# Token chunks of 124 instead of 106 in a convolution, attention and routing kernel, with x read a second time channels first and relu on ScalarE

## The chip, the core and the metric

The kernel runs on one core of one Trainium2 chip. The metric is device time in microseconds (us), from one launch to its end. The core has five engines that work at once, each through its own list of instructions in order: TensorE (PE in the profile; its weight loads are PEld), VectorE (DVE), ScalarE (ACT), GpSimd (POOL) and SyncE (SP), which here issues the transfers. They wait for each other through semaphores.

## What is computed

The reference, cut to what matters, for x of 16 sequences x 750 steps x 64 channels:

```python
# tokens: convolution over 9 steps, 64 -> 128 channels, 742 tokens a sequence
wsq   = sliding sum over 9 steps of sum(x*x, channels)
scale = where(sqrt(wsq) < 1, 1, 1 / (sqrt(wsq) + 1e-7))
h = relu(tanh(conv(x, kernel) * scale) + bias)
# gated delta attention, one state of 128 x 128 per sequence
q, k, v = silu(causal 4-tap convolution of linear(layernorm(h)));  q, k normalised
alpha, beta = sigmoid(linear(...)); gate = silu(linear(...))
for t: St = a*(St - b*(St k) k^T) + b * v k^T;  o_t = St q_t
h = h + linear(rmsnorm(o) * gate)
# mixture of 8 experts; each takes its best 1024 of the 11872 tokens
logits = layernorm(h) @ Wr; softmax over tokens; top 1024 per expert
out = h + scatter_add(weight * (gelu(x W1 + b1) W2 + b2))
```

## The kernel before, in words

There are two phases. `tokens_phase` does all up to the expert logits; `experts_phase` selects the tokens and runs the experts. The token phase cuts each sequence of 742 tokens into 7 chunks of T = 106. One unit of work, a "half" h, is one chunk of Q = 4 sequences; 16 sequences and 7 chunks make HALVES = 28 of them, taken in turn by two sets of buffers and PSUM banks (q = 0 and 1). A half passes five stages, one in each of five successive slots: window norm and convolution (in slot s = h), projections and keys (s - 1), the system of the delta rule and its inverse (s - 2), solution, output and state (s - 3), second layer norm and routing (s - 4). So SLOTS = HALVES + 4 = 32 slots run, and in the middle each slot does one stage of each of five halves.

The order inside a slot is written out by hand for each engine, as a list of lines such as

```python
for s in range(SLOTS):
    at(products_kq, s - 2)
    at(lambda h: invert_xy(h, 5), s - 3)
```

An instruction that waits holds up all that stands behind it on its engine, SP included: SP's list holds the loads, the stores and the round trip of the 16 x 16 diagonal blocks through a scratch tensor in memory (`zone`), by which VectorE inverts the blocks of all sequences at once.

The names that the prediction uses: `turn_x` (L434) transposes x on TensorE and `take_x` copies it out as xT for `convolve` (L451); `cut_tokens` (L1342) is the relu, on GpSimd. The inverse grows by merges: at level 4 and 5 `invert_p` makes P = inv x ua, ScalarE copies it to SBUF (`take_p`), `invert_xy` (L569 and L411) multiplies it on both sides, VectorE merges it (`merge_inv`, L1033); `invert_p_last` and `invert_y_last` are the last level. `products_kk` and `products_kq` are key-key and key-query products, `turn_v` the transposed values, `turn_inverse` (L550) the transposed block inverse, copied by `take_inverse`, `turn_x2` (L628) the transposed second norm, made by `norm_h2` (L833). ScalarE changes its function table four times in a slot (L854, L872, L876, L878) between a set with exp and ln and a set with silu and tanh. The nine causal taps of VectorE stand at L977.

Of the kernel before, what the change touches and what calls it, by code (L numbers as in the profile page):

```python
# [21 lines left out]
B, LX, CIN = 16, 750, 64  # L22
TAPS, F = 9, 128
L = LX - TAPS + 1
T = 106
CH = L // T
XR = T + TAPS - 2
XS = XR + 1
Q = 4
# [9 lines left out]
SIDE = 112  # L39
BS = 16  # L40
NB = SIDE // BS
HW = 64
GROUPS = B * CH
assert CH * T == L and B * E == 128


IDENT, TRI_LE, TRI_GT, BAND = 0, 128, 128 + T, 128 + 2 * T
CENTRE = BAND + T
# [18 lines left out]
def constants():  # L67
# [5 lines left out]
    c[:, BAND:BAND + T] = ((i >= j) & (i < j + TAPS))[:, :T]  # L73
    c[:, CENTRE:CENTRE + 128] = (i == j) - 1.0 / F
# [24 lines left out]
def tower(nc, x, consts, vecs, rows, wconv, wlin, wab, bab, wr, w1, b1, w2, b2, slots, out, x2_rows, logits, zone, ranks):  # L99
# [4 lines left out]
    with ctx:  # L104
# [3 lines left out]
        tokens_phase(nc, banks, cst, wr_sb, x, consts, vecs, rows, wconv, wlin, wab, bab, wr, out, x2_rows,  # L108
# [5 lines left out]
def tokens_phase(nc, banks, cst, wr_sb, x, consts, vecs, rows, wconv, wlin, wab, bab, wr, out, x2_rows,  # L114
                 logits, zone, f32, i32, ACT, X):
    ctx = ExitStack()
    with ctx:
# [20 lines left out]
        xin = pair("xin", [XS, Q, 2 * CIN])  # L138
        xsq = pair("xsq", [XS, Q, CIN])
        ssq = pair("ssq", [XS, Q])  # L140
# [51 lines left out]
        for names in ("xin_loaded", "xsq_done", "ssq_done", "xT_ready wsum_ready conv_ready xnT_ready",  # L192
                      "wmax_done wroot_done weps_done wrec_done wcol_done",
                      "xT_done tanh_done bias_done relu_done xstat_done xmom_done xeps_done xroot_done xshift_done "
# [61 lines left out]
        NW = 10  # L256
        x_t = x.rearrange("b t c -> t b c")
        out_t = out.rearrange("b t f -> t b f")
# [40 lines left out]
        with nc.Block() as block:  # L299

            @block.sync
            def _(sp):
                wait, wait_prev = waiter(sp), waiter_prev(sp)

                def load(h):
                    q, n, o, ch = part(h)
                    wait_prev("xsq_done", h)
                    wait_prev("xT_ready", h)
                    for s in range(2):
                        sp.dma_start(xin[q][0:XS - s, :, s * CIN:(s + 1) * CIN],  # L310
                                     x_t[bass.ds(ch * T + s, XS - s), bass.ds(o * 2 * Q + q * Q, Q), :])\
                            .then_inc(S["xin_loaded"][q], 16)

                def zero(q):
                    sp.wait_ge(S["st_done"][q], 1)
                    sp.dma_start(zone[q, :, :].rearrange("k x -> (k x)").rearrange("(p x) -> p x", p=112),
                                 st[q][0:112, 0:128]).then_inc(S["zone_in"][q], 16)
# [39 lines left out]
                def store_logits(h):  # L357
                    q, n, o, ch = part(h)
                    wait("lg_done", h)
                    sp.dma_start(logits[:, bass.ds(o * 2 * Q + q * Q, Q), bass.ds(ch * T, T)],  # L360
# [1628 lines left out]
```

## Time and profile before

| | |
|---|---|
| three runs | 1325.48, 1330.32, 1333.56 us; median 1330.32 |
| profiled execution | 1332.53 us, of which the span from first to last instruction is 1330.7 |
| busy: PE, PEld | 1039.3 us (78%), 836.4 us (63%) |
| busy: DVE, ACT, POOL | 844.6 us (63%), 755.4 us (57%), 714.3 us (54%) |
| mean granted TensorE clock | 0.882 of full speed |
| moved by DMA | 42.87 MB in 115064 packets |

Busy is the time in which an engine works on at least one instruction; matmuls are pipelined and their ends modelled, so a new group starts on PE about 0.16 us ahead of the modelled end of the one before. The shares are means over stages with different limits, so the rows below go by stretch.

### The profile page before, as it was taken

The numbers are of one execution on the slowest core, as the hardware profiler recorded it, in microseconds if no ns is written. First come the engines' busy times: TensorE is split into PE (matmuls) and PEld (weight loads), VectorE is DVE, ScalarE is ACT, GpSimd is POOL, SyncE is SP. The second block draws the span as 40 slices with busy tenths as digits, with TensorE's granted clock in tenths as the row PEclk, the third lists the DMA queues.
The fourth block names the chain that finished last, engine by engine and source line by source line (L and its number), as shares of the span: only waits on it lengthen the run. The fifth ranks groups of instructions, "written<-read, shape, count | busy, mean of one in ns | idle before, by whom it ended". The sixth has DMA issues, their size and how long they took to land. (4 is left out here: it accounts for less than half of the span.)

```text
span 1330.7 us, 22819 instructions
## 1 busy us (share of the span) xinstructions
PE 1039.3 (78%) x7382; PEld 836.4 (63%) x7382; DVE 844.6 (63%) x2822; ACT 755.4 (57%) x1971; POOL 714.3 (54%) x816
## 2 busy tenths in 40 slices
PE   2689998998999999999999899898761113888983
PEld 2467777777777777777777777777641112565552
DVE  2357778778778888888787777877324874233120
ACT  2556777777777777777777777776341001433431
POOL 0455665656655666566565566664110005678875
PEclk9769999999999999999999999997655555888887
DMA  3000111111111111111111111110002001334332
GB/s 89 0 13 15 28 27 31 31 28 28 28 28 28 31 30 29 28 29 28 27 31 30 28 28 27 27 28 21 19 17 71 0 1 48 56 60 76 59 55 26
DMA packets 115064, 42.87 MB, mean 32 GB/s; under 512 B 70516, under 2 KB 112404, under 8 KB 114948
## 3 DMA queue, kind: packets, MB, share of 16 engines
q1 hardware_dynamic: 102772, 32.85, 10.3%
q0 software_dynamic: 11264, 8.40, 4.7%
q8 instruction: 59, 0.97, 0.3%
q14 instruction: 57, 0.47, 0.1%
q10 hardware_dynamic: 912, 0.19, 0.1%
HBM read 23.00 MB, written 18.40 MB: 31 GB/s over the span
## 5 line engine op out<-in xcount | busy, mean ns | idle before, releaser
L977 DVE SCALAR_TENSOR_TENSOR act<-lin,vec,act 128x424 f32<-128x424 f32 x252 | 199.5, 792 | 5.0
L451 PE MATMUL bank<-conv_w,xT 128*106 128x128 f32 (+1 forms) x1120 | 163.5, 289 | 0.0
L451 PEld LDWEIGHTS bank<-conv_w,xT 128*106 128x106 f32 (+1 forms) x1120 | 133.0, 172 | 27.1 <-issue 0.5
L1928 POOL DMA_INDIRECT xs<-x_rows,idx x64 | 62.6, 979 | 136.2 <-DVE idx L1877 117.0
L411 PE MATMUL bank<-inv,ua 106*106 106x64 f32 (+1 forms) x672 | 76.0, 259 | 58.8 <-DVE inv L1033 35.1
L1938 POOL DMA_INDIRECT out<-y,idx x64 | 100.7, 1573 | 32.3 <-issue 18.3
L411 PEld LDWEIGHTS bank<-inv,ua 106*106 106x106 f32 (+1 forms) x672 | 63.8, 162 | 74.2 <-DVE inv L1033 44.5
L1408 POOL TENSOR_SCALAR act<-lin,vec 128x424 f32<-128x424 f32 x84 | 72.9, 873 | 17.1 <-PE bank L411 9.7
L1681 PE MATMUL bank<-xsT,w1s 128*128 128x512 f32 x128 | 77.3, 746 | 3.8 <-ACT hid L1736 3.8
L1898 DVE TENSOR_TENSOR y<-bank,b2s 128x512 f32<-128x512 f32 x16 | 11.1, 692 | 106.7 <-PE bank L1690 94.1
L1456 POOL TENSOR_TENSOR ue<-u,dec 106x512 f32<-106x512 f32 x28 | 32.3, 1153 | 83.5 <-DVE u L1190 83.5
L411 PE MATMUL bank<-invT,ps 106*106 106x64 f32 (+1 forms) x672 | 73.2, 256 | 1.5 <-ACT ps L678 0.5
L411 PEld LDWEIGHTS bank<-invT,ps 106*106 106x106 f32 (+1 forms) x672 | 65.1, 168 | 7.2 <-ACT ps L678 6.8
L678 ACT ACTIVATE lin<-bank,vec 128x424 f32<-128x424 f32 x84 | 50.8, 604 | 32.2 <-PE bank L465 32.2
L1316 POOL TENSOR_TENSOR xsq<-xin 114x256 f32<-114x256 f32 x28 | 17.6, 629 | 95.3 <-DMA xin<-in_x 92.9
L678 ACT ACTIVATE ps<-bank 106x256 f32<-106x256 f32 (+1 forms) x84 | 32.0, 381 | 64.4 <-PE bank L411 63.8
L1719 ACT ACTIVATE found<-bank 128x432 f32<-128x432 f32 x16 | 7.6, 528 | 106.3 <-PE bank L1651 106.3
L833 ACT ACTIVATE x2N<-h2N,hshift,hroot 106x128 f32<-106x128 f32 x112 | 46.1, 482 | 38.2 <-DVE hshift L937 38.1
L411 PE MATMUL bank<-st,act 128*106 128x128 f32 x448 | 64.1, 289 | 1.7 <-DVE pt L1018 1.7
L411 PEld LDWEIGHTS bank<-st,act 128*106 128x106 f32 x448 | 56.8, 181 | 13.4 <-issue 9.2
L1388 POOL TENSOR_SCALAR kcut<-ksq 106x4 f32<-106x4 f32 x28 | 6.7, 240 | 101.2 <-ACT bank L782 101.2
L1690 PEld LDWEIGHTS bank<-w2s,hid 128*128 128x128 f32 x512 | 58.4, 192 | 3.8 <-issue 3.8
(236 smaller groups left out, 3054.3 us busy)
## 6 DMA issues: line engine op xcount, KB each, us to landing
x_rows<-x2N SPq DMA_DIRECT2D x28, 212.0 KB
out<-h2N SPq DMA_DIRECT2D x28, 212.0 KB
xin<-in_x SPq DMA_DIRECT2D x28, 114.0 KB
xin<-in_x SPq DMA_DIRECT2D x28, 113.0 KB
ub<-zone SPq DMA_DIRECT2D x28, 112.0 KB
zone<-ua SPq DMA_DIRECT2D x168, 4.0 KB
w1s<-in_w SPq DMA_DIRECT2D x8, 256.0 KB, 2.9
w2s<-in_w SPq DMA_DIRECT2D x8, 256.0 KB, 3.5
```

Source lines behind the costliest of these rows:

```text
L411: m = nc.tensor.matmul(dst(i), lhs(i), rhs_(i), start=True, stop=True)
L451: m = nc.tensor.matmul(pD(q, 0, i), xT[q][p0:128, i, tap:tap + T], conv_w[p0:128, k, :], start=(k == 0), stop=(k == 4))
L678: nc.scalar.activation(dst, src, fn, **kw).then_inc(S[done][q], 1)
L833: by_sequence("x2_done", q, lambda i: nc.scalar.activation(x2N[q][:, i, :], h2N[q][:, i, :], ACT.Identity, bias=hshift[q][:, i:i + 1], sca ...
L977: inc(nc.vector.scalar_tensor_tensor(tiles(act[j][q]), lin[j][q][:, :, k:k + T], v(V_CW + DW * j + k), tiles(act[j][q]), ALU.mult, ALU.add ...
L1316: inc(nc.gpsimd.tensor_tensor(xsq[q][:, :, :], xin[q][:, :, 0:CIN], xin[q][:, :, 0:CIN], ALU.mult), "xsq_done", q)
L1408: inc(nc.gpsimd.tensor_scalar(tiles(act[j][q]), lin[j][q][:, :, 0:T], v(V_CW + DW * j), v(V_CB + j), ALU.mult, ALU.add), "tap0_done", q)
L1456: inc(nc.gpsimd.tensor_tensor(tiles(ue[q], 128), tiles(u[q], 128), along(tiles(dec[q])[:, :, T - 1], 128), ALU.mult), "ue_done", q)
L1681: nc.tensor.matmul(banks[2 + f % 2][:, :], w1s[j][:, f * 128:(f + 1) * 128], xsT[j][:, h * 512:(h + 1) * 512], start=True, stop=True)\
L1690: m = nc.tensor.matmul(banks[4 + h][:, g * 128:(g + 1) * 128], hid[h * FC + f][:, g * 128:(g + 1) * 128], w2s[j][:, f, :], start=(f == 0), ...
L1928: nc.gpsimd.indirect_dma_start(xs[e % RING][:, g, :], None, x2_rows, bass.IndirectOffsetOnAxis(idx[:, e, g:g + 1], 0)).then_inc(gathered[e ...
L1938: nc.gpsimd.indirect_dma_start(rows, bass.IndirectOffsetOnAxis(idx[:, e, HALF_T * h + g:HALF_T * h + g + 1], 0), y[e % 2][h][:, g, :], Non ...
```

## The change

T becomes 124, so a sequence takes CH = 6 chunks, the last with LAST = 122 real tokens and two padded ones: 24 halves, 28 slots. x is padded in memory to 752 steps and given a second time with the channels first (`in_xt`), from which SP loads xT directly; `turn_x` and `take_x` go. The row-wise load brings 124 rows of x and, apart, the 8 steps that overhang each sequence's chunk (`xov`), whose squares enter the window sum through a second matmul. `cut_tokens` moves from GpSimd to ScalarE. The five orders are written anew; a table load is issued only where the set changes. The expert phase keeps its lists of 106 tokens (TE).

```diff
-T = 106
-CH = L // T
+T = 124
+CH = -(-L // T)
+LAST = L - (CH - 1) * T
+OVER = TAPS - 1
+LP = CH * T + OVER
-SIDE = 112
+SIDE = 128
...
                 def load(h):
                     wait_prev("xsq_done", h)
-                    wait_prev("xT_ready", h)
+                    sp.dma_start(xin[q][:, :, :], x_t[bass.ds(ch * T, T), bass.ds(o * 2 * Q + q * Q, Q), :])
+                    sp.dma_start(xov[q][:, :], x[bass.ds(o * 2 * Q + q * Q, Q), bass.ds(ch * T + T, OVER), :])
+                def load_turned(h):
+                    wait_prev("conv_ready", h)
                     for s in range(2):
-                        sp.dma_start(xin[q][0:XS - s, :, s * CIN:(s + 1) * CIN],
-                                     x_t[bass.ds(ch * T + s, XS - s), bass.ds(o * 2 * Q + q * Q, Q), :])
+                        sp.dma_start(xT[q][64 * s:64 * s + 64, :, :],
+                                     x_c[:, bass.ds(o * 2 * Q + q * Q, Q), bass.ds(ch * T + s, XR)])
...
-                def turn_x(h):
-                    for i in range(Q):
-                        m = nc.tensor.transpose(bank(q, 0)[:, i * XR:(i + 1) * XR], xin[q][0:XR, i, :], ...)
                 def window(h):
+                    wait_prev("rhs_done", h)
+                    nc.tensor.matmul(bank(q, 1)[0:T, 0:Q], c(BAND, T, T), ssq[q][:, :], start=True, stop=False)
+                    nc.tensor.matmul(bank(q, 1)[0:T, 0:Q], c(BAND_OVER, Q * OVER, T), ovsq[q][:, :],
+                                     start=False, stop=True)
                 def convolve(h):
-                    wait("xT_done", h)
+                    pe.wait_ge(S["xT_loaded"][q], 32 * n + 32)
...
+                def cut_tokens(h):                                    # ScalarE
+                    wait("bias_done", h)
+                    act_("relu_done", q, hN[q][:, :, :], th[q][:, :, :], ACT.Relu)
...
-                def cut_tokens(h):                                    # GpSimd
-                    inc(nc.gpsimd.tensor_scalar(hN[q][:, :, :], th[q][:, :, :], 0.0, 0.0, ALU.max, ALU.add), ...)
...
                     at(products_kq, s - 2)
-                    at(lambda h: invert_xy(h, 5), s - 3)
+                    at(invert_p_last, s - 3)
                     at(turn_v, s - 2)
+                    at(turn_x2, s - 4)
...
                     at(lambda h: invert_p(h, 5), s - 2)
+                    at(lambda h: invert_xy(h, 5), s - 2)
```

On TensorE, where one slot passes into the next, the order before was this (`ps0,invT0` and `invT0,ps0` are `invert_xy` at levels 4, then 5; `act01,act11` is `products_kq`; `cst,act21` is `turn_v`):

```order
L569 MATMUL bank3<-ps0,invT0 106x64 x4
L411 MATMUL bank3<-invT0,ps0 106x64 x4
L411 MATMUL bank2<-inv0,ua0 106x64 x4
L411 MATMUL bank5<-act01,act11 106x106 x4
L569 MATMUL bank3<-ps0,invT0 106x64 x4
L411 MATMUL bank3<-invT0,ps0 106x64 x4
L411 MATMUL bank4<-cst,act21 106x128 x4
L411 MATMUL bank2<-inv0,ua0 42x64 x4
L411 MATMUL bank5<-st1,act11 106x128 x4
L411 MATMUL bank3<-invT0,ps0 64x42 x4
L628 MATMUL bank6<-cst,x2N1 128x106 x4
```

The same place now (`act10` is `products_kk`, `act00,act10` is `products_kq`):

```order
L590 MATMUL bank7<-ps1,invT1 124x64 x4
L438 MATMUL bank7<-invT1,ps1 124x64 x4
L438 MATMUL bank0<-act10 124x124 x4
L438 MATMUL bank6<-inv1,ua1 124x64 x4
L590 MATMUL bank7<-ps1,invT1 124x64 x4
L438 MATMUL bank7<-invT1,ps1 124x64 x4
L438 MATMUL bank1<-act00,act10 124x124 x4
L438 MATMUL bank6<-inv1,ua1 60x64 x4
L438 MATMUL bank0<-cst,act20 124x128 x4
L649 MATMUL bank2<-cst,x2N0 128x124 x4
L438 MATMUL bank7<-invT1,ps1 64x60 x4
L438 MATMUL bank1<-st0,act10 124x128 x4
```

`products_kk` now stands between the level-4 product and the next `invert_p`, level 5 follows its `invert_p` at once, `products_kq` stands behind it, and `turn_x2` comes three groups earlier.

On ScalarE, from the exponential of the running decays to the second norm, before:

```order
L678 ACTIVATE eg<-bank 128x8
L878 ACT_TABLE_LOAD
L678 ACTIVATE kN<-bank 106x512
L678 ACTIVATE inv<-bank 106x4x106
L782 ACTIVATE bank,ksq<-bank 106x128 x4
L678 ACTIVATE ps<-bank 106x16x16
L698 ACTIVATE th<-bank,wcol 106x128 x4
L789 ACTIVATE bank,qsq<-bank 106x128 x4
L678 ACTIVATE ps<-bank 106x8x32
L678 ACTIVATE act<-act 128x424
L854 ACT_TABLE_LOAD
L833 ACTIVATE x2N<-h2N,hshift,hroot 106x128 x4
```

And now:

```order
L698 ACTIVATE kN<-bank 124x512
L698 ACTIVATE eg<-bank 128x8
L877 ACT_TABLE_LOAD
L698 ACTIVATE ps<-bank 124x16x16
L803 ACTIVATE bank,ksq<-bank 124x128 x4
L712 ACTIVATE th<-bank,wcol 124x128 x4
L698 ACTIVATE ps<-bank 124x8x32
L810 ACTIVATE bank,qsq<-bank 124x128 x4
L698 ACTIVATE act<-act 128x496
L877 ACT_TABLE_LOAD
L698 ACTIVATE hN<-th 124x512
L854 ACTIVATE x2N<-h2N,hshift,hroot 124x128 x4
```

The table load now stands directly ahead of the level-4 copy `ps`, the level-5 copy stands ahead of the query squares, and the relu (`hN`) stands between the other load and the second norm.

On SP, one slot before:

```order
L326 DMA zone<-ua 16x4x16 x6
L326 DMA zone<-ua 10x4x16
L335 DMA ub<-zone 112x1x256
L310 DMA xin<-in_x 114x4x64
L310 DMA xin<-in_x 113x4x64
L366 DMA x_rows<-x2N 106x4x128
L343 DMA zone<-own 28x4x32
L346 DMA zone<-nb 28x8x8
L360 DMA logits<-lg 8x4x106
L353 DMA diag<-zone 106x4x16
L372 DMA out<-h2N 106x4x128
```

And now:

```order
L397 DMA out<-h2N 124x4x128
L325 DMA xin<-in_x 124x4x64
L327 DMA xov<-in_x 32x1x64
L350 DMA zone<-ua 16x4x16 x7
L350 DMA zone<-ua 12x4x16
L359 DMA ub<-zone 128x1x256
L390 DMA x_rows<-x2N 124x4x128
L384 DMA logits<-lg 8x4x124
L334 DMA xT<-in_xt 64x4x131 x2
L367 DMA zone<-own 32x4x32
L370 DMA zone<-nb 32x8x8
L377 DMA diag<-zone 124x4x16
```

The store of h2 and the load of x now stand ahead of the write of the system and the read of its blocks, and the load of xT behind the logits' store.

## Rows read from the trace of the kernel before

**Rows 1.** Windows by stage: length, busy per engine (instructions), PE clock, DMA share, GB/s

```profile
0.00:26.50 26.50, 1.50 (x6) 1.09 (x6) 6.58 (x46) 3.11 (x3) 1.11 (x11) 1.00 0.39 108
26.50:118.00 91.50, 70.89 (x398) 54.54 (x398) 43.94 (x136) 49.67 (x126) 41.51 (x50) 0.78 0.05 11
118.00:883.10 765.10, 697.61 (x5522) 579.83 (x5521) 608.16 (x1996) 564.69 (x1587) 472.70 (x583) 1.00 0.12 28
883.10:1006.70 123.60, 88.19 (x520) 74.70 (x518) 58.08 (x195) 63.62 (x151) 35.67 (x46) 0.68 0.08 21
1006.70:1330.70 324.00, 181.09 (x942) 126.20 (x942) 127.88 (x451) 74.28 (x106) 163.29 (x128) 0.71 0.27 45
```

**Rows 2.** Source view of the convolution's line: ns min/median/max, first and last start

```profile
L451 PE MATMUL bank<-conv_w,xT x1120: 268/273/544, 26.5 to 888.6; 128*106 128x128 f32 x150, 64*106 64x128 f32 x37
```

**Rows 3.** Window of one slot, from one convolution's start to the next one's

```profile
500.40:532.19 31.79, 28.95 (x233) 24.05 (x231) 25.39 (x85) 23.57 (x67) 19.10 (x24) 1.00 0.13 29
```

**Rows 4.** Timeline, PE: start, length, idle ahead of it and its releaser

```profile
509.31 0.96 PE L411 MATMUL bank<-inv,ua 106*106 106x64 f32 x8 [0.86 <-ACT inv L678]
...
513.43 0.96 PE L411 MATMUL bank<-inv,ua 106*106 106x64 f32 x8 [0.53 <-DVE inv L1033]
514.23 0.94 PE L411 MATMUL bank<-act 128*106 128x106 f32 x8
515.01 0.88 PE L569 MATMUL bank<-ps,invT 106*106 106x64 f32 x8
515.72 0.91 PE L411 MATMUL bank<-invT,ps 106*106 106x64 f32 x8
...
518.33 0.64 PE L411 MATMUL bank<-inv,ua 64*42 64x64 f32 x8 [0.78 <-DVE inv L1033]
...
522.88 0.58 PE L459 MATMUL bank<-cst,xN 106*128 106x106 f32 x4 [0.63 <-ACT xN L705]
523.30 1.04 PE L411 MATMUL bank<-u,pt 106*106 106x128 f32 x8
524.18 0.88 PE L465 MATMUL bank<-xn,lin_w 128*128 128x424 f32 x2
...
527.95 0.55 PE L434 MATMUL bank<-cst,xin 113*128 113x113 f32 x4
```

**Rows 5.** Timeline, ACT and SP's queue: the same columns

```profile
506.75 0.18 ACT L678 ACTIVATE eg<-bank 128x8 f32<-128x8 f32 x1 [1.13 <-PE bank L503]
506.95 1.28 ACT L878 ACT_TABLE_LOAD   x1
508.24 0.60 ACT L678 ACTIVATE kN<-bank 106x512 f32<-106x512 f32 x1
...
511.58 0.30 ACT L789 ACTIVATE bank<-bank 106x128 f32<-106x128 f32 x1
...
512.55 3.05 SPq L326 DMA_DIRECT2D zone<-ua  x7
512.62 0.21 ACT L789 ACTIVATION_READ_ACCUMULATOR bank<-bank 106x1 f32 x1
514.43 0.38 ACT L678 ACTIVATE ps<-bank 106x256 f32<-106x256 f32 x1 [1.60 <-PE bank L411]
514.71 0.55 ACT L678 ACTIVATE act<-act 128x424 f32<-128x424 f32 x1
...
517.96 1.65 ACT L833 ACTIVATE x2N<-h2N,hshift,hroot 106x128 f32<-106x128 f32 x4 [1.40 <-DVE hshift L937]
```

**Rows 6.** Tile view of hN: the relu on GpSimd

```profile
L1342 POOL TENSOR_SCALAR hN<-th x28: 1927/1937/1946, 36.7 to 897.1; 106x512 f32<-106x512 f32 x28
```

**Rows 7.** Tile view of xin: issues of its loads, first and last start

```profile
L310 SPq DMA_DIRECT2D xin<-in_x x56: 228/457/6492, 15.5 to 869.7; - x56
```

**Rows 8.** Windows with the 113-row load's packets, then the 106-row store's; columns of rows 1

```profile
520.50:525.00 4.50, 3.87 (x32) 3.17 (x31) 3.95 (x13) 2.84 (x8) 1.38 (x3) 1.00 0.08 18
526.50:529.50 3.00, 3.00 (x19) 1.80 (x18) 2.86 (x12) 1.99 (x7) 2.05 (x4) 1.00 0.14 41
```

More of the change, by code:

```diff
@@ L96, in constants, with tower @@
     return c
-def tower(nc, x, consts, vecs, rows, wconv, wlin, wab, bab, wr, w1, b1, w2, b2, slots, out, x2_rows, logits, zone, ranks):
+def tower(nc, x, x_turned, consts, vecs, row_bias, wconv, wlin, wab, bab, wr, w1, b1, w2, b2, slots, out, x2_rows, logits, zone, ranks):
     f32, bf16, i32, u32 = mybir.dt.float32, mybir.dt.bfloat16, mybir.dt.int32, mybir.dt.uint32
@@ L365, in store_x2 @@
                     wait("x2_done", h)
[L366 removed]
+                    sp.dma_start(x2_t[bass.ds(ch * T, rows(ch)), bass.ds(o * 2 * Q + q * Q, Q), :],
+                                 x2N[q][0:rows(ch), :, :])\
                         .then_inc(S["x2_stored"][q], 16)
@@ L678, in act_ @@
                     nc.scalar.activation(dst, src, fn, **kw).then_inc(S[done][q], 1)
-                def take_x(h):
-                    q, n, _, _ = part(h)
-                    wait("xT_ready", h)
-                    act_("xT_done", q, xT[q][:, :, :],
-                         bank(q, 0)[:, 0:Q * XR].rearrange("p (i t) -> p i t", i=Q), ACT.Copy)
                 def by_sequence(done, q, work):
@@ L848, in _, with table @@
                 sc.wait_ge(weights_loaded, 16 * NW)
+                loaded = [SILU_SET]
                 nc.scalar.preload_act_table_set(SILU_SET)
+                def table(name, s, behind):
+                    if loaded[-1] != name and any(0 <= s - k < HALVES for k in behind):
+                        loaded.append(name)
+                        nc.scalar.preload_act_table_set(name)
                 sc.wait_ge(cleared, 11)
                 for s in range(SLOTS):
-                    at(lambda h: take_p(h, 5), s - 3)
                     at(lambda h: silu(h, 2), s - 2)
-                    nc.scalar.preload_act_table_set(LOG_SET)
+                    table(LOG_SET, s, [1])
+                    at(cut_tokens, s - 1)
                     at(norm_h2, s - 4)
@@ L1642, in _ @@
                 pe.wait_ge(ranks_in, 32)
-                nc.tensor.matmul(banks[2][0:GROUPS, 0:E], before[:, :], rank_in[:, :, T - 1], start=True, stop=True)\
+                nc.tensor.matmul(banks[2][0:GROUPS, 0:E], before[:, :], rank_in[:, :, TE - 1], start=True, stop=True)\
                     .then_inc(first_ready, 1)
```

220 lines of the change are left out of this document (116 added, 104 removed).

## The prediction

> **What bounds the kernel now.** I read the windows by stage first [rows 1]. The token phase lasts until 1006.7 us and falls into a run-in, a long even middle of 765.1 us in which TensorE is busy 91% of the time at a granted clock of 1.00 (the 2.4 GHz level), and a drain of 123.6 us at 0.68. The 324.0 us behind it are the expert phase, in which the change alters only constants; I keep them. So the middle decides, and there the unit is the slot. The convolution starts first at 26.5 and last at 888.6, the latter being the 40th instruction of its group, some 5.5 us behind the group's start [rows 2]: 27 intervals in 856.6 us, 31.73 on the mean. One slot in the middle takes 31.79, of which PE works 28.95, DVE 25.39, ACT 23.57 and POOL 19.10 [rows 3]. PE's timeline has the missing 2.80 us in four waits: 0.86 before the level-4 `invert_p` (for ScalarE's copy of the inverse), 0.53 before that of level 5, 0.78 before the last level (both for VectorE's merges), 0.63 before the transposes of xN [rows 4]. So PE sets the pace, and adds short waits where a chain through another engine returns with nothing left to do in between.
>
> **The change, part by part.** *Fewer slots.* 24 halves instead of 28: 23 intervals between convolutions instead of 27. All hangs on the length of the new slot.
>
> *Wider work on PE, per slot.* A group of eight with 106 weight columns takes 0.78 us from start to start with 106 moving columns and 0.71 with 64 [rows 4]: the weights set the pace, not what moves. With 128 moving columns it takes 0.88 (from 523.30 to 524.18) [rows 4], and that is as much as 124 weight columns can cost by the same measure (0.75 x 124/106 = 0.88). Hence: groups that move 128 columns (the convolution, states, values, solution) stay as they are; the eight groups of eight that move 106 or 64 (kk, kq, two `invert_p`, two pairs in `invert_xy`) gain at most 0.12 each, 0.96; the four sets of transposes some 0.06 each, 0.25. The six wide products (four projections, decays, routing) take 0.72 net of the modelled tail of 0.16 and scale by 496/424 to 0.84: 0.72 together. Gates, the convolution's partial rows and the second window matmul: 0.4 together, an estimate from the same groups. `turn_x` goes: 0.55 with its tail, some 0.45 net [rows 4]. The sum is +1.88, so 30.8 us of PE work per slot. Between 0 (all hidden in rounding) and full scaling (28.95 x 124/106 = 33.9) this lies nearer the lower end, since most groups move 128 columns before and after.
>
> *Waits, by the new order.* The old four change. `products_kk` (0.9 us) now stands between the level-4 product and `invert_p` 5, and `products_kq` before the last level, so the waits of 0.53 and 0.78 are filled. The norm of x stands late enough: I find its copy done 0.6 us before PE arrives. Three new ones come, all on ScalarE's list. Count from the end of `pair_decays`.
> First, `invert_xy` 4. PE does `project_out` (0.88), the inverse's transposes, running decays and key transposes (some 1.4), `invert_p` 4 (0.9) and query transposes (0.46), and is through at 3.8 (tail 3.9). ScalarE can copy the keys at 2.4 (0.60), takes the small exponential (0.18), then loads a table (1.28) and only then makes the level-4 copy (0.38) [rows 5]: 4.9. Wait 1.0. Before, the load stood ahead of the key copy.
> Second, `invert_xy` 5 stands directly behind its `invert_p`, so the copy (0.38) and two hand-overs are bare: 0.5. ScalarE is free for it: key squares (1.2) and tanh are done by 7.3, `invert_p` 5 ends near 8.7.
> Third, `turn_x2`. From the level-5 copy at 9.2 ScalarE does the query squares (511.58 to 512.83: 1.25), the last silu (0.55 x 496/424, about 0.63), a load (1.28), the relu and the second norm (1.65) [rows 5]. For the relu I take 0.63, near the key copy's 0.60 for as many columns; its bounds are the silu's 0.55 and GpSimd's 1.94 [rows 5, 6], the latter 1.3 us more a slot. So 14.6. PE from the same point has 1.7 + 0.9 + 0.6 + 0.9 = 4.1 us to do and stands at 13.4 (tail included). Wait 1.2.
> From there PE runs through: by the same count, with durations scaled as above, the layer-norm copy, updates, outputs and VectorE's chain come out 0.3 to 1.7 us ahead of it. Waits together 2.7, slot 30.8 + 2.7 = 33.5.
>
> A table load could cost more. In the rows the exponential ends at 506.93, the load starts at 506.95, and the key copy starts at 508.24, just where the load ends [rows 5]: 1.28 and nothing around it. The Trainium skill (ScalarE: Activation LUTs, What ACT_TABLE_LOAD costs) states some 1.38 us of drain on top, 2.66 for each switch; by that the first and third wait would grow by 1.38 each, the slot would be 36.3 and the time about 1304. This trace does not bear it out, so the sum goes by 1.28.
>
> *Other engines.* VectorE, scaled whole by 124/106, has 29.7 us in a slot of 33.5; ScalarE loses the copy of xT and gains a relu of about its size, and scaled whole stands at 27.6; GpSimd loses 1.94. None becomes the bound by its sum. But VectorE's taps end only some 0.3 us early for ScalarE's silu, table load and pair exponentials; if they cost 10% more than I take, the slot grows by up to 1.
>
> *SP and DMA.* The store of h2 now waits for h2 near the slot's end, and the loads and the block round trip stand behind it. By my count VectorE wants the blocks some 9 us after the system is made. Seven issues of the write take 3.05 [rows 5], so eight take 3.5; with the read and two landings I estimate 7. The load of xT is behind the logits' store and has some 2 us in hand before the convolution. I cost both at nothing; without that cover each us late is a us per slot.
>
> *Ends.* The first x was issued at 15.5 [rows 7] and the first convolution began at 26.5 [rows 2]; it had to wait for a 113-row transfer, which runs on little of the DMA (share 0.08, 18 GB/s [rows 8]), and for transposes. Now xT comes directly: 5 us earlier, bounds 0 and 8. The drain works at half clock for much of its time; wider work adds 2 us to 123.6.
>
> **Rivals.** *The waits vanish* (VectorE and ScalarE run ahead of my count): 30.8 a slot, 23 x 2.7 = 62 us less, 1178. Against it: two of the waits stand between neighbours in the order.
> *It does not do what it says: all work scales with the columns.* 31.79 x 124/106 = 37.2 a slot, 0.4% under before, about 1325. For it: the projections do scale. Against it: the 128-column groups and ScalarE's and VectorE's fixed parts do not.
> *Slower, by the transfers.* The 113-row load moves 18 GB/s at a share of 0.08, about 1.3 of 16 DMA engines, the 106-row store 41 at 0.14, about 2.2 [rows 8]: the row count seems to set how many engines a transfer gets. If 124 rows ran like 113, the load would take 7 us, each store 254 KB at half of 41, 12 us. With h2's store and the load, 19 us would stand ahead of the system's write, and the blocks would land some 9 us past their place in VectorE's list, which holds up everything: 43 a slot, about 1457. It decides when the round trip is more than 4 us late. The Trainium skill (DMA: Bandwidth & Descriptors, Why a DMA increments its semaphore by 16 and not by 1) has the largest count up to 16 that divides the outer dimension: four engines for 124 rows, two for 122; the rates of 113 and 106 rows agree with it, so I give this little.
> *Slower, by the clock.* In the run-in and the drain PE is busy 77% and 71% and the granted clock is 0.78 and 0.68; in the middle, at 91%, it is 1.00 [rows 1]. The new slot has 92%, but longer single waits (1.2 against 0.86). At 0.85 the slot would be 30.8/0.85 + 2.7 = 38.9, about 1364; below 0.89 it is slower than before.
>
> **How the numbers follow.** The run-in's window lies between convolution starts and holds three intervals in 91.5 us [rows 1], 3.9 less than three of 31.79; I keep that. Span: 21.5 + (23 x 33.5 - 3.9) + 125.6 + 324.0 = 1237.7; the profiled execution before took 1332.53 for its span of 1330.7, so 1240. That execution lies 0.17% above the median of 1330.32; the difference is within my bounds. Break-even against the median is a slot of 37.4.
> The slot's own bounds are 32.3 (waits at half) and 35.4 (VectorE's taps late by 1, PE work dearer by 0.9): 1212 to 1284. Chances: this case 0.80; waits vanish 0.06; all scales 0.05; transfers 0.03; clock 0.03; something between that stays above the range, 0.03. The range of the likeliest case holds 0.8, so it is also mine. A measurement of this kernel tells about 0.5% from no change. Faster by more: 0.90; within: 0.04; slower: 0.06.
>
> **What would show it.** In the profile after, convolutions start every 33.5 us, 24 of them; PE is busy 92% in the middle at clock 1.00; its largest waits are before `invert_xy` 4 and 5, released by ScalarE's ps, and before `turn_x2`, released by x2N, 1.0, 0.5 and 1.2 us; the waits for the merges and for xN are gone; groups moving 128 columns still take 0.88; the first convolution starts near 21. Wrong would be a wait for DMA on VectorE before the blocks or on PE before the convolution, a clock under 1.00 in the middle, or a wait that I did not see on GpSimd's or VectorE's list.

## The result and the profile after

| | before | after |
|---|---|---|
| median | 1329.86 us (1325.48 to 1333.56, 4 runs) | 1295.12 us (1283.01 to 1306.69, 4 runs) |
| ratio | | 0.971, 95% interval 0.9623 to 0.9796 |
| profiled execution, its span | 1332.53, 1330.7 | 1306.69, 1304.9 |

The change is faster, but by 35 us where 90 were predicted, and above the range of 1212 to 1284. The profiled execution is the longest of the four, so the sums below are made against its own span; its mean granted clock over the whole run is 0.837, that of the other three 0.842 to 0.856, and that of the four executions of run 1 below 0.878 to 0.896.

The windows by stage of the kernel after (length, busy of PE, PEld, DVE, ACT, POOL, PE clock, DMA share, GB/s; from the first start of the convolution to its last, cut at 115.90, 8.5 us ahead of the fourth start; then to the load of the logits, then the experts) answer to [rows 1]. The last two rows are one slot at full clock, for [rows 3], and a stretch inside the middle:

```profile
23.90:115.90 92.00, 75.31 (x349) 60.26 (x349) 39.35 (x118) 43.91 (x109) 33.39 (x43) 0.72 0.07 15
115.90:862.10 746.20, 699.33 (x4602) 573.87 (x4602) 562.73 (x1726) 487.02 (x1328) 391.12 (x490) 0.91 0.15 32
862.10:980.85 118.75, 83.13 (x522) 66.99 (x520) 64.26 (x197) 50.99 (x150) 37.69 (x49) 0.78 0.10 22
980.85:1304.90 324.05, 181.69 (x942) 125.62 (x942) 127.94 (x451) 74.31 (x106) 162.90 (x128) 0.71 0.26 45
418.30:452.70 34.40, 31.73 (x230) 25.64 (x229) 27.78 (x86) 24.10 (x67) 19.37 (x24) 1.00 0.16 35
...
317.10:334.20 17.10, 16.63 (x84) 15.44 (x83) 6.43 (x27) 9.11 (x26) 6.27 (x12) 0.50 0.17 40
```

The middle runs at a clock of 0.91 instead of 1.00, although PE is busy 94% of it. The slot at full clock is 34.40 (33.5 predicted), and eight stretches of 13.7 or 17.1 us after 116 us are at 0.50, the 1.2 GHz level; a ninth, of 23.9, lies across 116. The page cuts the span into 40 slices of 32.6 us and gives the granted clock of each in tenths. From the fifth digit to the 26th, the middle, those under 9 are these stretches:

```profile
PEclk9776799998889997989999797898765555887887
```

PE's timeline of the slot at full clock (start, length, idle ahead of it and its releaser) answers to [rows 4]:

```profile
425.48 1.11 PE L438 MATMUL bank<-lin_w,xg 128*124 128x128 f32 x8 [0.31 <-DVE st L1238]
...
427.69 1.08 PE L438 MATMUL bank<-inv,ua 124*124 124x64 f32 x8
428.61 0.66 PE L539 MATMUL bank<-cst,act 128*124 128x128 f32 x4
430.30 1.08 PE L590 MATMUL bank<-ps,invT 124*124 124x64 f32 x8 [1.04 <-ACT ps L698]
431.22 1.03 PE L438 MATMUL bank<-invT,ps 124*124 124x64 f32 x8
432.08 1.08 PE L438 MATMUL bank<-act 128*124 128x124 f32 x8
...
434.45 1.08 PE L590 MATMUL bank<-ps,invT 124*124 124x64 f32 x8 [0.47 <-ACT ps L698]
...
439.62 0.64 PE L649 MATMUL bank<-cst,x2N 124*128 124x124 f32 x4 [0.65 <-ACT x2N L854]
...
443.66 0.38 PE L460 MATMUL bank<-ssq,cst 124*124 124x4 f32 x2
443.97 0.37 PE L461 MATMUL bank<-ovsq,cst 32*124 32x4 f32 x2
444.28 0.64 PE L480 MATMUL bank<-cst,xN 124*128 124x124 f32 x4
444.75 1.04 PE L438 MATMUL bank<-u,pt 124*124 124x128 f32 x8
445.63 1.06 PE L486 MATMUL bank<-xn,lin_w 128*128 128x496 f32 x2
446.53 0.93 PE L492 MATMUL bank<-ab_w,xn 128*124 128x2 f32 x8
...
452.25 0.64 PE L636 MATMUL bank<-cst,oN 124*128 124x124 f32 x4 [0.20 <-DVE oN L1231]
```

The reader is to see the three waits that were forecast, 1.04, 0.47 and 0.65, and two small ones that were not, 0.31 and 0.20: 2.67 in all, less than the 2.80 before. ScalarE's timeline of the same place answers to [rows 5]; the relu's row is the one of hN:

```profile
428.38 0.17 ACT L698 ACTIVATE eg<-bank 128x8 f32<-128x8 f32 x1
428.57 1.28 ACT L877 ACT_TABLE_LOAD   x1
429.87 0.38 ACT L698 ACTIVATE ps<-bank 124x256 f32<-124x256 f32 x1
...
437.40 0.63 ACT L698 ACTIVATE hN<-th 124x512 f32<-124x512 f32 x1
437.93 1.63 ACT L854 ACTIVATE x2N<-h2N,hshift,hroot 124x128 f32<-124x128 f32 x4
```

And PE's timeline where the clock falls, at 317.10:

```profile
314.92 1.08 PE L590 MATMUL bank<-ps,invT 124*124 124x64 f32 x8 [1.04 <-ACT ps L698]
315.83 1.03 PE L438 MATMUL bank<-invT,ps 124*124 124x64 f32 x8
316.70 1.61 PE L438 MATMUL bank<-act 128*124 128x124 f32 x8
318.11 1.76 PE L438 MATMUL bank<-inv,ua 124*124 124x64 f32 x8
```

All eight falls after 116 us come at this place, 1.2 to 3.4 us after the wait of 1.04 begins, and 13.7 or 17.1 us pass before the clock is back. The wait itself stands in every slot of the middle; the falls follow it in eight of the last 20.

The account against the predicted span of 1237.7 is this. The first convolution starts at 23.9 instead of 21.5: +2.4. From there to the last, 838.2 us pass instead of 766.6: 21 intervals at 34.40 and the two short ones of the run-in (27.01 and 31.58) would be 781.0, so +14.4 is work and +57.2 is the clock (the nine slots that hold a stretch are together 56.7 longer than nine of 34.40). The drain is 118.75 instead of 125.6, -6.9. Together 1304.9.

### The profile page after: what moved, and what is told of

Its sections match the earlier page's. It is cut to its first block and busy times, and to the rows that moved or that the text cites. A ratio compares the mean times of both kernels' runs of the same rounds, so it can differ in the third digit from the quotient of the medians.

```text
span 1304.9 us, 19987 instructions
## 1 busy us (share of the span) xinstructions
PE 1040.4 (80%) x6414; PEld 827.7 (63%) x6414; DVE 801.0 (61%) x2538; ACT 657.5 (50%) x1691; POOL 626.4 (48%) x720
## 5 line engine op out<-in xcount | busy, mean ns | idle before, releaser
L1010 DVE SCALAR_TENSOR_TENSOR act<-lin,vec,act 128x496 f32<-128x496 f32 x216 | 196.9, 921 | 2.6
L472 PE MATMUL bank<-conv_w,xT 128*124 128x128 f32 (+1 forms) x960 | 144.1, 294 | 0.0
L472 PEld LDWEIGHTS bank<-conv_w,xT 128*124 128x124 f32 (+1 forms) x960 | 121.4, 189 | 22.2 <-issue 2.3
L877 ACT ACT_TABLE_LOAD x96 | 123.2, 1283 | 1.7
L1435 POOL TENSOR_SCALAR act<-lin,vec 128x496 f32<-128x496 f32 x72 | 79.1, 1104 | 92.7 <-PE bank L438 74.3
L590 PE MATMUL bank<-ps,invT 124*124 124x64 f32 x384 | 61.7, 313 | 35.8 <-ACT ps L698 35.8
L438 PE MATMUL bank<-invT,ps 124*124 124x64 f32 (+1 forms) x576 | 80.2, 293 | 0.0
L438 PE MATMUL bank<-inv,ua 124*124 124x64 f32 (+1 forms) x576 | 78.3, 289 | 1.7 <-DVE inv L1066 1.1
L438 PEld LDWEIGHTS bank<-invT,ps 124*124 124x124 f32 (+1 forms) x576 | 72.5, 206 | 5.3 <-issue 3.2
L438 PEld LDWEIGHTS bank<-inv,ua 124*124 124x124 f32 (+1 forms) x576 | 70.7, 201 | 7.8 <-issue 2.0
L438 PE MATMUL bank<-act 128*124 128x124 f32 x384 | 67.5, 333 | 2.0 <-ACT bank L803 1.9
```

The source lines that it names most:

```text
L438: m = nc.tensor.matmul(dst(i), lhs(i), rhs_(i), start=True, stop=True)
L472: m = nc.tensor.matmul(pD(q, 0, i), xT[q][p0:128, i, tap:tap + T], conv_w[p0:128, k, :], start=(k == 0), stop=(k == 4))
L590: nc.tensor.matmul(half(q, 3, i), d(invT, q, i)[:, 0:T], blocks(d(ps, q, i), lev, 0), start=True, stop=True)
L877: nc.scalar.preload_act_table_set(name)
L1010: inc(nc.vector.scalar_tensor_tensor(tiles(act[j][q]), lin[j][q][:, :, k:k + T], v(V_CW + DW * j + k), tiles(act[j][q]), ALU.mult, ALU.add ...
L1435: inc(nc.gpsimd.tensor_scalar(tiles(act[j][q]), lin[j][q][:, :, 0:T], v(V_CW + DW * j), v(V_CB + j), ALU.mult, ALU.add), "tap0_done", q)
```

## The experiments

The theories at the start. **A:** the clock falls because of PE's wait of 1.04 us, longer than any in the middle before (0.86). **B:** it falls because of the wider work and what comes with it. C, a rival about the place or the table load, came with the seventh run; D, that a wait counts together with what stands beside it, after the eighth. D first named other waits as neighbours; the groups that move few columns came into it with run 11, after run 10 had been seen.

**1. The wait taken away** (after, ScalarE's table load behind the squares of k, so that it no longer stands ahead of the level-4 copy):

```diff
-                    table(SILU_SET, s, [0, 1])
                     at(lambda h: take_p(h, 4), s - 2)
                     at(square_k, s - 1)
+                    table(SILU_SET, s, [0, 1])
                     at(tanh, s)
```

> The changed kernel with one line moved: ScalarE loads the silu and tanh table behind the level-4 copy and the key squares instead of ahead of them (both run in either set). The wait of 1.04 us before invert_xy 4 should go, about 1 us a slot: 33.4 instead of 34.40 in slots at full clock. Theory A (that wait, the longest in the slot, is what the granted clock falls after): no stretch at half clock in the middle of the token phase, every slot about 33.4, 1215 to 1240 us. Theory B (the clock falls because of the wider work or the higher load, whatever the waits): stretches of 13 to 17 us at half clock stay in about a third of the slots, and only the 1 us a slot is won, 1262 to 1280 us.

Measured: 1237.72 us, ratio 0.9322 (0.9277 to 0.9367). Its middle in the windows:

```profile
81.00:783.60 702.60, 667.04 (x4774) 538.47 (x4774) 575.14 (x1766) 506.40 (x1373) 404.14 (x507) 1.00 0.16 35
```

The clock is 1.00 throughout this window, with the same operations at the same width, so B in its plain form falls. The slot is 33.33. Two slots take 34.85 and 35.35: there GpSimd waits 2.96 us for xov.

**2. A longer wait in the kernel before** (`take_inverse` behind `square_k`):

```diff
-                    at(take_inverse, s - 2)
                     at(square_k, s - 1)
+                    at(take_inverse, s - 2)
```

> The kernel before (chunks of 106) with one line moved: ScalarE copies the transposed inverse behind the key squares, so PE's wait of 0.86 us before invert_p 4 grows to about 2.0; nothing else is touched. Theory A: stretches at half clock appear behind that wait in the middle of the token phase, which had all but none; slots of 33.0 at full clock and several us more where the clock falls; over 1385 us. Theory B: the work is that of before, so the clock stays at 1.00 and only the longer wait is paid, 28 x 1.2 = 33 us, about 1363 us.

Measured: 1446.63 us, ratio 1.0894 (1.0792 to 1.0995). PE waits 2.10 before `invert_p` 4, and the clock of the middle is 0.89:

```profile
202.10 0.96 PE L411 MATMUL bank<-inv,ua 106*106 106x64 f32 x8 [2.10 <-ACT inv L678]
```

I read it as A; what limits that reading are the runs 8 to 10.

**3. The relu back on GpSimd** (after):

```diff
-                    at(cut_tokens, s - 1)                             # ScalarE
...
+                    inc(nc.gpsimd.tensor_scalar(hN[q][:, :, :], th[q][:, :, :], 0.0, 0.0, ALU.max, ALU.add),
+                        "relu_done", q)
...
+                    at(cut_tokens, s)                                 # GpSimd
```

> The changed kernel with the relu back on GpSimd behind the bias. If the relu's 0.63 us on ScalarE is what PE waits for before turn_x2 (0.65), that wait goes and a slot at full clock takes 33.8 instead of 34.40. The rival: GpSimd's 1.94 us stand ahead of the root for the second norm, so the shift on VectorE and the level-5 merge behind it come late, PE waits there or before turn_x2 as long, and the slot stays at 34.4 or grows to 35. The wait of 1.04 before invert_xy 4 is untouched, so by theory A the stretches at half clock stay, 1280 to 1310 us.

Measured: 1304.81 us, ratio 0.9826 (0.9747 to 0.9905). The slot at full clock is 34.42: the wait before `turn_x2` goes, and in its place PE waits 0.78 for the last merge. The wait of 1.04 stays, and so do the half-clock stretches (nine in the middle). The relu's place is worth nothing that this run can tell.

**4. Chunks of 106 in the new kernel** (all else as after; the zeroing of `zone` is cut to match):

```diff
-T = 124
+T = 106
...
-SIDE = 128
+SIDE = 112
```

> All of the change but the chunk length: 28 halves of 106 tokens with the new orders, xT read directly and the relu on ScalarE. A slot at full clock: 34.40 less the widths of 1.9 us, about 32.4, with the same three waits of about 1.0, 0.5 and 0.6. Theory A: the same wait stands before invert_xy 4, so the clock falls here too in about a third of the slots: 1370 to 1410 us, slower than the kernel before. Theory B: the narrower work keeps the clock at 1.00, about 1340 us.

Measured: 1410.88 us, ratio 1.066 (1.0585 to 1.0736). The wait is 1.05 here too, and 13 half-clock stretches of 3.4 to 20.5 us come with 106 rows, ten of them behind this wait and three of 3.4 us behind one of 0.94 before `turn_x2`: the width is not needed for them. The slot at full clock is 33.5 to 34.5, longer than before with the same chunk: GpSimd waits up to 3.9 us for the eight overhanging steps, and PE waits 0.94 before `turn_x2` and 0.90 before `project_g` (that the first brings the others no run here tests). The new orders alone lose; it is the 124 that pays for them.

**5. The loads a slot earlier** (the first experiment's kernel; the load of x ahead of the store of h2):

```diff
+                load(0)
                 for s in range(SLOTS):
-                    at(load, s)
...
+                    at(load, s + 1)
                     at(store_h2, s - 3)
```

> The changed kernel with the table load moved behind the squares of k, as in the first experiment, and the loads of x issued one slot earlier on SP, ahead of the store of h2. In the first experiment two slots of 23 took 34.85 and 35.35 us where the others take 33.3 to 33.7, and there GpSimd waited 2.96 us for the eight overlapping rows of x (xov). If that load is late because it stands behind the store of a last chunk (122 rows) on SP's queue, the odd slots fall to 33.4 and the time falls by 3 to 5 us, to about 1233. If the store of h2 and the system's write and read then come too late behind the loads, VectorE or PE shows a new wait for a DMA and the time stays or rises, 1238 to 1260. Theory A of the clock (it falls after PE's single wait of 1.0 us or more) expects no half-clock stretch in the middle, since no such wait comes back.

Measured: 1227.32 us, ratio 0.924 (0.9185 to 0.9296), the fastest kernel of this study. Middle and one slot:

```profile
85.00:781.80 696.80, 665.09 (x4769) 537.65 (x4768) 574.24 (x1767) 503.90 (x1372) 402.62 (x506) 1.00 0.16 35
...
381.98:415.33 33.35, 31.79 (x230) 25.65 (x229) 27.60 (x86) 24.21 (x67) 19.36 (x24) 1.00 0.16 35
```

The odd slots are gone (the two are 32.80 and 33.53), so the load stood late behind the stores. SP's issue of the overhanging steps now takes 1.1 us at the median, where it takes 4.6 in the changed kernel:

```profile
L327 SPq DMA_DIRECT2D xov<-in_x x24: 845/1113/1937, 16.7 to 751.0; - x24
```

More came than they explain: from the last convolution to the logits it is 120.2 instead of 127.8, with less of that stretch at half clock (59.9 against 79.1).

**6. Chunks of 106 with the later table load** (the edits of runs 4 and 1 together):

> Chunks of 106 as before, all else as changed, and the table load moved behind the squares of k. Theory A (the half-clock stretches come from the wait of 1.04 us before the level-4 pair, whatever the chunk length) expects the stretches to vanish here too, and slots of 33.0 to 33.8 us (the 34.0 of the run with chunks of 106, less the wait), so 28 slots and 1350 to 1375 against 1411 without the later load. Theory B (what brings them is the wait for the load of x or the order's many short waits of 0.6 to 0.9 us in a slot) expects them to stay, at 1390 to 1410. Against the first experiment (1237.7 with chunks of 124) the difference is what the chunk length alone is worth: at slots of the same length 4 x 33.3 = 133 us.

Measured: 1371.48 us, ratio 1.0317 (1.0263 to 1.0372), inside A's range. Of the stretches three are left, of 3.4 and 10.2 us, and the middle is at 0.99, though PE idles 95.7 of its 815.4 us, some 4.0 in a slot. A long wait is not needed either: at 633.9 the clock falls for 10.2 us with no wait ahead but 0.23 and the 0.47 shown, among groups that move 64 columns:

```profile
632.18 0.96 PE L590 MATMUL bank<-ps,invT 106*106 106x64 f32 x8 [0.47 <-ACT ps L698]
...
633.72 1.50 PE L438 MATMUL bank<-act 128*106 128x106 f32 x8
```

Against the first experiment the chunk length alone is worth 133.8 us, where four slots of 33.3 make 133.

**7. The wait put back at another place** (the first experiment's kernel, the level-5 copy behind the squares of q):

```diff
-                    at(lambda h: take_p(h, 5), s - 2)
                     at(square_q, s - 1)
+                    at(lambda h: take_p(h, 5), s - 2)
```

> The first experiment's kernel, with ScalarE's copy of the level-5 product moved behind the squares of q (1.2 us), so that PE waits some 1.5 us in one piece before the level-5 pair, 5 us later in the slot than the place of the wait that was taken away; the wait for x2N (0.4) should vanish for it. At full clock the slot is 33.35 + 1.05 - 0.4 = 34.0. Theory A (one longer wait anywhere in the busy stream brings the clock down) expects half-clock stretches again in a third of the slots or more and 1290 to 1350. Rival C (it is that place in the slot, or the table load itself running while PE works, that brings the clock down, not the length of the wait) expects a clock of 1.00 in the middle and 1245 to 1260.

Measured: 1281.51 us, ratio 0.9644 (0.9594 to 0.9693), below A's range but 44 us above the first experiment. The slots without a stretch take 33.35 at the median, as there, not the 34.0 expected: with the longer wait those of 0.35 before `turn_x2` and 0.18 before the last merge are gone. So nearly all of the 44 us is the clock. That of the middle is 0.94, with eight stretches of 6.8 to 13.7 us, each 2.2 to 3.5 us after the new wait begins. PE's timeline around the one that starts at 490.1:

```profile
486.95 0.98 PE L438 MATMUL bank<-inv,ua 124*124 124x64 f32 x8
489.23 1.12 PE L590 MATMUL bank<-ps,invT 124*124 124x64 f32 x8 [1.30 <-ACT ps L698]
490.14 1.87 PE L438 MATMUL bank<-invT,ps 124*124 124x64 f32 x8
```

C falls: the table load is where run 1 has it, and the place is another.

**8, 9 and 10. The wait before `invert_p` 4 made longer in small steps** (the kernel before; the small exponential issued once, twice and four times more, into a spare tile):

```diff
                 def exp_running(h):
...
+                    for k in range(4):
+                        nc.scalar.activation(spare[:, k, h * 2 * Q:(h + 1) * 2 * Q], bank(q, 1)[:, 0:2 * Q], ACT.Exp)
                     act_("eg_done", q, eg[q][:, :], bank(q, 1)[:, 0:2 * Q], ACT.Exp)
```

> The kernel before, with the small exponential of the running decays done twice on ScalarE (0.18 us, the first into a spare tile), so that PE's longest wait, the one before the level-4 invert_p, grows from 0.86 to about 1.04, the length that it has in the changed kernel; nothing else changes. By its work this costs 28 x 0.18 = 5 us: 1331 to 1336. Theory A (a single wait of this length brings the clock down, where 0.86 hardly does) expects half-clock stretches of more than 10 us in a third of the slots and 1360 to 1400. If no such stretch comes, the length of the single wait is not all that counts, and the time is near 1333.

> The kernel before with the small exponential issued two more times into a spare tile (once more made PE's wait before the level-4 invert_p 0.94 us, 0.08 more than 0.86, and brought no half-clock stretch). The wait should be 1.02, near the 1.04 of the changed kernel; its other waits and its work stay. By the work alone 1328 + 28 x 0.16 = 1333. Theory A (a single wait as long as the changed kernel's brings the clock down) expects half-clock stretches of 10 us and more in some slots, up to a third of them: 1345 to 1390. Rival D (the length of the single wait decides only together with what the new order has beside it, such as the wait of 0.31 five us ahead and of 0.47 behind it) expects none and 1330 to 1337.

> The kernel before with the small exponential issued four more times: the wait before the level-4 invert_p should be 1.18 us. By the work alone 1328 + 28 x 0.32 = 1337. Theory A expects half-clock stretches of 10 us and more in a third to half of the slots, between the run with 1.02 and the one with 2.10 (1446.6): 1370 to 1420. Rival D expects a clock of 1.00 in the middle and 1334 to 1342.

Measured: waits of 0.94, 1.00 and 1.14 (each repeat costs 0.07 to 0.08, so the first run fell short of the length it was made for); 1331.27, 1337.81 and 1334.82 us; ratios 1.0016 (0.9981 to 1.0052), 1.0059 (1.0026 to 1.0092) and 1.0046 (1.0003 to 1.0088). Runs 9 and 10 have no half-clock stretch in the middle; run 8 has one of 6.8 us in its last slot (at 875.3), behind the wait of 0.81 for the last merge, and the kernel before has two of 3.4 us (at 170.1 and 647.9) behind the same wait. The last one's middle in the windows, and PE's timeline around the wait:

```profile
118.00:888.90 770.90, 695.64 (x5529) 577.74 (x5528) 608.33 (x1997) 572.76 (x1689) 473.85 (x584) 1.00 0.12 28
```

```profile
510.70 1.04 PE L412 MATMUL bank<-lin_w,xg 128*106 128x128 f32 x8
512.89 0.96 PE L412 MATMUL bank<-inv,ua 106*106 106x64 f32 x8 [1.14 <-ACT inv L679]
513.68 0.60 PE L519 MATMUL bank<-cst,act 128*106 128x128 f32 x4
514.12 0.91 PE L412 MATMUL bank<-act 128*106 128x106 f32 x8
```

A wait longer than the changed kernel's 1.04, and waits of 3.09 in a slot (1.14, 0.52, 0.80, 0.63) against 2.67, leave the clock at 1.00. So A, as a rule on the single wait, fell, and so does the sum of the waits. What differs is what stands beside the wait: here eight matmuls that move 128 columns ahead of it, and behind it eight that move 64, then transposes and products of 128 and 106 columns; after the change, eight that move 64 and four transposes ahead, and sixteen that move 64 behind.

**11. The same wait between other neighbours** (the kernel before):

```diff
-                    at(products_kk, s - 1)
                     at(lambda h: invert_xy(h, 4), s - 2)
+                    at(products_kk, s - 1)
...
-                    nc.scalar.preload_act_table_set(SILU_SET)
                     at(take_k, s - 1)
                     at(take_inverse, s - 2)
-                    at(square_k, s - 1)
+                    nc.scalar.preload_act_table_set(SILU_SET)
+                    at(delay, s - 2)
                     at(lambda h: take_p(h, 4), s - 2)
+                    at(square_k, s - 1)
```

(`delay` is nine copies of 128 x 8 into a spare tile.)

> The kernel before with one wait of the same length as in the run with four more exponentials (1.14 us, no half-clock stretch), but between other neighbours. On ScalarE the table load moves from ahead of the copies of k and of the inverse to ahead of the level-4 copy, with nine tiny copies behind it, and the squares of k come after; on TensorE the kk products move from ahead of the level-4 pair to behind it. By my count the wait of 0.86 before the level-4 invert_p vanishes, a wait of 1.0 to 1.2 comes before the level-4 pair, whose sixteen matmuls move 64 columns, behind eight that move 64 and the transposes of q, as in the changed kernel; and the wait of 0.53 before the level-5 invert_p is filled by the kk products, so that a slot has less waiting (2.5) than in the run with four more exponentials (3.1). Rival D (the wait counts together with the sparse work beside it: groups that move few columns for the time that their weights take) expects half-clock stretches of 10 us and more in a quarter of the slots or more, and 1350 to 1400. If only the waiting counts, alone or summed, it expects none and 1315 to 1335.

Measured: 1469.79 us, ratio 1.1078 (1.099 to 1.1167); the clock of the middle is 0.87, with 13 half-clock stretches of 6.8 to 27.3 us in the middle. PE's timeline around the fall at 479.1:

```profile
475.48 0.96 PE L412 MATMUL bank<-inv,ua 106*106 106x64 f32 x8
476.27 0.60 PE L519 MATMUL bank<-cst,act 128*106 128x128 f32 x4
478.06 0.96 PE L570 MATMUL bank<-ps,invT 106*106 106x64 f32 x8 [1.18 <-ACT ps L679]
478.85 1.43 PE L412 MATMUL bank<-invT,ps 106*106 106x64 f32 x8
480.07 1.72 PE L412 MATMUL bank<-act 128*106 128x106 f32 x8
483.25 1.70 PE L412 MATMUL bank<-inv,ua 106*106 106x64 f32 x8 [1.46 <-DVE inv L1039]
```

A wait of 1.18 does here what 1.14 did not do in run 10. My count missed the wait of 1.46 for VectorE's merge, so the slot does not have less waiting, and the time is above D's range. But that wait begins at 481.79, after the fall, so it did not bring this one. Of the 13 falls twelve come like it, 1.8 to 2.6 us after the wait of 1.18 begins and ahead of the other; one, of 6.8 us, comes behind the wait of 1.46.

**12. A longer wait where the work is dense** (the fifth experiment's kernel; VectorE makes oN later):

```diff
-                    at(outputs, s - 3)
                     at(lambda h: tap(h, 0, 1), s - 1)
                     at(gates, s - 1)
+                    at(delay, s - 3)
+                    at(outputs, s - 3)
```

> The fifth experiment's kernel (chunks of 124, later table load, loads ahead; 1227, no half-clock stretch) with a wait put where TensorE's work is densest: VectorE makes the outputs oN behind the first tap, the gates and three tiny operations (1.1 us) instead of ahead of them, so that TensorE's wait of 0.20 before the transposes of o grows to about 1.3, the length of the wait that brought half-clock stretches in nine places of the seventh experiment. Ahead of it stand two groups that move 128 and 496 columns, behind it the transposes and the 40 matmuls of the convolution. By the work alone the slot grows by 0.8 to 1.1 (other waits shrink): 34.2 to 34.5, and 1245 to 1255. Rival D (a wait counts together with the sparse work beside it) expects a clock of 1.00 in the middle and that time. Theory A (a single wait above the 0.87 of the kernel before brings the clock down, at 124 columns if not at 106) expects half-clock stretches in a third of the slots, as in the changed kernel and the seventh experiment, and 1275 to 1310.

Measured: 1241.99 us, ratio 0.937 (0.9301 to 0.9439), and the middle in the windows, then PE's timeline at the wait:

```profile
120.30:799.60 679.30, 630.14 (x4549) 514.20 (x4548) 542.49 (x1759) 482.74 (x1315) 370.25 (x484) 1.00 0.16 35
```

```profile
386.92 1.06 PE L440 MATMUL bank<-ue,kN 124*128 124x128 f32 x8
387.95 1.07 PE L512 MATMUL bank<-xn,lin_w 128*128 128x496 f32 x2
390.48 0.64 PE L638 MATMUL bank<-cst,oN 124*128 124x124 f32 x4 [1.45 <-DVE oN L1233]
390.96 5.88 PE L474 MATMUL bank<-conv_w,xT 128*124 128x128 f32 x40
```

The wait of 1.45 comes in every slot, the slot is 34.05, and the clock stays at 1.00. (One stretch of 3.4 us, in the slot that is not yet full, ends where the window begins; it comes 1.9 us after such a wait.) The 14.7 us over the fifth run agree with the wait's price: 23 x 0.7 = 16. With the seventh run, where 1.30 before the level-5 pair brought the clock down, this is D at 124 columns, as the runs 10 and 11 are at 106. (The seventh run's places were eight, not nine.)

## Why the prediction was wrong, point by point

**The step that failed** is the clock of 1.00 in the middle, on which the sum rests. The rival "slower, by the clock" was seen, with its condition ("longer single waits (1.2 against 0.86)"), and given 0.03. That chance rested on PE's busy share, 92% against 91%. The share does not tell the clock: the middle after is busy 94% and stands at 0.91. It also looked at the wait that was taken to be longest, before `turn_x2`, and not at the one before the level-4 pair, which stands between groups that move 64 columns. Of the 67.2 us by which the span was missed, 57.2 are the clock. The nine stretches hold 153.6 us at half clock; less than half of that is lost, in part since waits shrink there. The rival's price came out near: by its own working a clock of 0.91 makes the slot 30.8/0.91 + 2.7 = 36.5 and the time 1240 + 23 x 3.0 = 1309, and the profiled execution took 1306.69. That is in part luck: the slots from the fourth start on are 36.9 on the mean, since PE's work was put too low, and the drain, 6.9 shorter than predicted, makes up for it.

Shown is that the wait of 1.04 brings the falls (run 1 against after), that its length does not by itself (runs 10 and 12), and, by two pairs of runs with waits of about one length (11 against 10, 7 against 12), that it counts among neighbours that move few columns. A wait of 2.10 brings them at a place where 1.14 does not (2 against 10), so length counts as well. The Trainium skill (TensorE: Matmul & The Clock Gate, A second HAM failure mode: psum-queue depth-cycling) tells of a kernel whose frequent short idle times between groups of matmuls make the clock swing between its levels; the trace after agrees, with idle times of 1.04 us and levels of 1.00 and 0.50. What it is about the neighbours (the columns that move, or the time that the weights take) no run here separates, nor what decides after which of the equal waits the clock falls (eight of 20 in the changed kernel, twelve of 24 in run 11).

**PE's work per slot** was 31.7, not 30.8 (34.40 - 2.67). The terms that were mis-sized: the window's two pairs of matmuls take 0.62 together (443.66 to 444.28), 0.50 more than the one pair before (0.12, the first of the rows below), where the prediction had 0.4 for the growth of this, the gates and the convolution's partial rows; a group with 124 weight columns that moves 64 takes 0.92 or 0.86 (430.30 to 431.22 to 432.08), where 0.88 was to be the most; a wide product takes 0.84 to 0.92 where no wait follows (0.90 from 445.63 to 446.53) instead of 0.84. And PE's busy time holds the modelled tail of 0.16 once for each wait, of which there are now five instead of four. The kernel before:

```profile
531.67 0.26 PE L441 MATMUL bank<-ssq,cst 114*106 114x4 f32 x2
531.79 0.56 PE L615 MATMUL bank<-cst,oN 106*128 106x106 f32 x4
```

**The waits** came at their places and for their releasers, 1.04, 0.47 and 0.65 where 1.0, 0.5 and 1.2 were forecast, and those for the merges and for xN are gone. The third is about half as long, since PE arrives later, by the work that was mis-sized: 13.8 us behind the end of `pair_decays` (425.17 to 438.97) instead of 13.4. That the sum is still the predicted 2.7 is luck: the two small waits, 0.31 and 0.20, for VectorE's updates and outputs, which the prediction had ahead of PE, stand in for what the third lacks. **The relu** takes the predicted 0.63. **The table load** takes 1.28 and the next copy starts 0.02 behind it (428.57, 429.87), so the drain of the Trainium skill (ScalarE: Activation LUTs, What ACT_TABLE_LOAD costs) does not show here either.

**The transfers** were rightly put off the path as a whole: in the middle no wait for the blocks or for xT shows on VectorE or PE. The eight overhanging steps were not looked at: SP's issue of them takes 4.6 us at the median and GpSimd waits 42.3 us for them in all, the wait on GpSimd's list that was named as a sign of being wrong. In the slot at full clock PE shows none of it; in run 1 it makes two slots long, as run 5 shows.

**The ends:** the first convolution came 2.6 us earlier, not 5, and the drain got shorter by 4.9 rather than longer by 2. **The rivals** on the other side, all work scaling and the transfers, did not come about: 34.40 is not 37.2, and a group that moves 128 columns takes 0.88 (444.75 to 445.63) as before [rows 4].

That run 1 lands at 1237.7, near the predicted 1240, does not make the sum right for a kernel without the falls: its slot of 33.33 has 0.9 more work than the predicted slot of 33.5 and is without the wait of 1.04, and the two happen to cancel. The range has a slip: waits at half make a slot of 32.15, not 32.3, so its lower end would be 1209.

Not tried: the direct read of xT undone at 124, since `turn_x` would then take 131 rows on 128 partitions. Open too: how many stretches the other executions of the changed kernel (1283 to 1300) had, since one was profiled; their mean clocks, 0.842 to 0.856, only suggest that they had some.

## What to carry to other kernels

Read the granted clock where a new wait falls, not the engine's busy share: of two waits of about 1.1 us, the one behind a group that moves 128 columns cost its own length (run 10), and the one with groups that move 64 on both sides was followed by 13.7 to 27.3 us at half clock in twelve slots of 24 (run 11). When a reordering puts a wait among such groups, move the work that makes it wait (here one table load on ScalarE, 57 us, of which the wait itself is some 25) before anything else. And weigh a change of tile size apart from the reordering that comes with it: 124 instead of 106 was worth 134 us (run 6 against run 1), while the new orders at the old size made the kernel 3 to 7% slower (runs 6 and 4).

## What the runs showed of the hardware that was not expected

A single wait of 1.04 us in an engine that is busy 92% of the slot was followed by up to 17.1 us at the 1.2 GHz level; a wait of 1.45 ahead of the convolution's transposes and matmuls (run 12) by none in the window of its middle. With 106 weight columns, a fall of 10.2 us came with no wait ahead of it longer than 0.47 (run 6). Through such a stretch a group of eight matmuls with 124 weight columns and 64 moving ones takes 1.76 instead of 1.08 us on its row. The issue of the small load of xov, 32 rows of 64 floats, holds SP's queue for 4.6 us at the median (0.9 at the least), where the store of h2, 124 rows of 512 floats, holds it for 0.27; the small load stands behind that store and the load of x. Where it is issued ahead of the store (run 5), it holds the queue for 1.1, so most of the 4.6 comes with what stands ahead.
